# A new order of the calls within a unit's slot on five queues

**Profiler page.** One profiled execution on the slowest core, in us unless ns is written; L12 is line 12 of the kernel. 1 busy time (PEld: TensorE's weight loads), 2 busy tenths in 40 slices (PEclk: granted clock), 3 DMA queues, 4 the chain that ended last, 5 costly groups with the idle time before them and its releaser, 6 DMA issues.

```text
span 967.6 us, 31762 instructions; the slowest of 8 cores (949.6 to 967.6 us)
## 1 busy us (share of the span) xinstructions
PE 784.4 (81%) x11036; PEld 468.7 (48%) x11036; DVE 608.2 (63%) x993; ACT 586.3 (61%) x1231; POOL 353.4 (37%) x328
## 2 busy tenths in 40 slices
PE   2287898976788788988889888898889888898884
PEld 1112332322456555655556555555556565565552
DVE  4396576711565676765767756677766757676552
ACT  0302655556566676867767776676858666676732
POOL 9101231222433553354433544335434344333220
PEclk9656999999699899989999999999989999998997
DMA  3352021200464455455444555345554453444320
GB/s 87 87 65 73 2 43 31 65 16 1 128 174 131 125 172 144 122 141 165 131 128 125 160 156 157 104 117 142 164 154 118 139 157 106 128 121 133 102 52 14
DMA packets 80275, 105.97 MB, mean 110 GB/s; under 512 B 14040, under 2 KB 55912, under 8 KB 79864
## 3 DMA queue, kind: packets, MB, share of 16 engines
q1 hardware_dynamic: 80120, 103.93, 39.5%
HBM read 24.32 MB, written 1.71 MB: 27 GB/s over the span
## 4 chain that ended last, share of the span: by engine, by line
PE 27%; issue 11%; ACT 10%; DMA 9%; SPq 7%; DVE 7%; POOL 2%; ACTq 1%; DVEq 0%; POOLq 0%
DMA swp<-raw 6%; SPq L724 4%; PE pqk L1142 4%; PE pqk L1229 4%; PE pqk L1150 4%; PE pscore L1166 3%; DMA rinv<-rinvc 3%; PE pout L1211 2%; ACT sq L1015 2%; DVE qkn L881 1%; ACT rinvc L1027 1%; PE py L1221 1%; PE pturn L1182 1%; POOL prob L819 1%; ACT raw L1011 1%
## 5 line engine op out<-in xcount | busy, mean ns | idle before, releaser
L819 POOL TENSOR_TENSOR prob<-prob,rec 128x320 f32<-128x320 f32 x96 | 89.1, 928 | 318.9 <-DVE rec L899 318.9
L815 POOL TENSOR_TENSOR rot<-rot,swp 128x640 f32<-128x640 f32 x96 | 149.9, 1561 | 91.2 <-DVE swp L872 91.2
L872 DVE TENSOR_TENSOR rot<-raw,table 128x640 f32<-128x640 f32 x96 | 98.7, 1028 | 86.9 <-ACT raw L1016 86.6
L429 ACT ACTIVATE a_work<-a_pS 128x640 f32<-128x640 f32 x128 | 88.3, 704 | 106.9 <-PE a_pS L481 104.9
L872 DVE TENSOR_TENSOR swp<-swp,table 128x640 f32<-128x640 f32 x96 | 85.5, 891 | 71.6 <-DMA swp<-raw 71.1
L1011 ACT ACTIVATE raw<-pqk,scales 128x320 f32<-128x320 f32 x96 | 50.6, 527 | 94.6 <-PE pqk L1142 94.5
L1150 PE MATMUL pqk<-sq,consts 128*64 128x320 f32 x384 | 77.2, 476 | 34.8 <-ACT sq L1015 34.5
L376 DVE TENSOR_REDUCE a_halfmax<-a_pG 128x1 f32<-128x512 f32 x120 | 79.4, 687 | 39.2 <-PE a_pG L462 37.5
L881 DVE SCALAR_TENSOR_TENSOR qkn<-rinv,rot 128x640 f32<-128x640 f32 x96 | 89.0, 927 | 12.4 <-DMA rinv<-rinvc 11.3
L310 POOL TENSOR_TENSOR a_diag<-a_work,a_misc 128x128 f32<-128x128 f32 x80 | 36.4, 454 | 160.6 <-ACT a_work L429 157.0
L1211 PEld LDWEIGHTS pout<-probt,vals_past 64*64 64x64 f32 x1152 | 59.0, 135 | 48.7 <-issue 48.7
(11 more groups left out here) (164 smaller groups left out, 1843.6 us busy)
## 6 DMA issues: line engine op xcount, KB each, us to landing
swp<-raw SPq DMA_DIRECT2D x192, 160.0 KB, 2.2
rinv<-rinvc SPq DMA_DIRECT2D x384, 80.0 KB, 2.2
vals_past<-vals_own SPq DMA_DIRECT2D x24, 384.0 KB, 4.6
raw_w<-in_w_qk SPq DMA_DIRECT2D x24, 256.0 KB, 3.0
raw_w<-in_w_v SPq DMA_DIRECT2D x12, 256.0 KB, 3.6
wo<-in_w_oB SPq DMA_DIRECT2D x24, 128.0 KB, 2.5
vals_past<-vals_own SPq DMA_DIRECT2D x24, 128.0 KB, 2.4
w<-in_w SPq DMA_DIRECT2D x6, 384.0 KB, 3.6
```

The lines of the kernel that those rows point to most:

```text
L429: nc.scalar.activation(prob[:, n % NPROB, :].rearrange("p (c n) -> p c n", c=C), chunks((pS0, pS1)[n % 2]), ACT.Exp, scale=SCALE_A).then_i ...
L815: nc.gpsimd.tensor_tensor(rot[:, u % 2, :, :], rot[:, u % 2, :, :], swp[:, u % 2, :, :], ALU.add).then_inc(rotated, 1)
L819: nc.gpsimd.tensor_tensor(prob[:, u % 2, 0:NB, :], prob[:, u % 2, 0:NB, :], rec[:, u % 2, :].rearrange("p (b o) -> p b o", o=1).broadcast_ ...
L872: nc.vector.tensor_tensor(dst[:, u % 2, :, :], src[:, u % 2, :, :], table[:, which:4:2, cols], ALU.mult).then_inc(done, 1)
```

**Starting point.**

- time, median of 3 runs: 984.63 us (977.88 to 984.73)
- profiled execution, its own time: 969.2 us
- span of the slowest core in it: 967.6 us (cores 949.6 to 967.6)
- TensorE busy: 784.4 us (81%)
- VectorE / ScalarE / GpSimd busy: 608.2 / 586.3 / 353.4 us
- granted TensorE clock, mean of that core: 0.92
- chain that ended last, by engine: PE 27%, issue 11%, ACT 10%, DMA 9%, SPq 7%, DVE 7%, POOL 2%

**Task.**

```python
for i in range(DEPTH):                                   # DEPTH = 6
    x = attn_layer(shift_tokens(x), Wqkv[i], q_scale[i], k_scale[i], Wo[i]) + x
    x = ffn_layer(shift_tokens(x), ln_g[i], ln_b[i], W1[i], b1[i], W2[i], b2[i]) + x
...
# attn_layer: 16 heads of 64, windows of 32 keys and the 32 before them
    q = l2norm(q) * qs
    k = l2norm(k) * ksc
    q = q * cos * scale + rotate_half(q) * sin * scale
    k = k * cos * inv + rotate_half(k) * sin * inv
    out = local_attention(q, k, v)
    return out.transpose(0, 2, 1, 3).reshape(b, n, INNER) @ Wo
# ffn_layer: layer norm, two halves of W1, exact gelu gate, W2
    xn = (x - mu) / jnp.sqrt(var + 1e-05) * g + bln
    a, gate = jnp.split(xn @ W1 + b1, 2, -1)
    return a * jax.nn.gelu(gate, approximate=False) @ W2 + b2
```

**Patch.** Every queue gets a new order of its calls within a slot. On TensorE the projection comes first, then the scores, the output projection, the transposes; the gate and upper matmuls of the feed-forward come after the value products. ScalarE copies k and squares ahead of the gates, and takes the logarithm ahead of the exponentials. Four calls are split so that another call can stand between the parts (`take_qk` into `take_k`, `square_qk`, `take_q`; `soften` into `maxima`, `subtract`; `denominators` loses `reciprocals`), and two waits on `squared` are added, because q is now copied after other work.

```diff
@@ sync @@
+                for k in splits_of(s - 2, RING) if s > 1 else ():
+                    load_raw(k)
+                swap(s)
+                if at in (2, 6):
+                    lay_across(f, at // 4)
+                if at in (1, 5):
+                    lay_within(f, at // 4)
...
                 last_denominators(s)
-                swap(s)
+                spread(s)
                 if f % C and at in (0, 3):
                     lay_halo(f, at // 3)
...
-                for k in splits_of(s - 2, RING) if s > 1 else ():
-                    load_raw(k)
@@ gpsimd @@
+                for k in splits_of(s - 1) if s else ():
+                    split_low(k)
                 if older is not None:
                     add_rotated(older)
-                for k in splits_of(s - 1) if s else ():
-                    split_low(k)
@@ vector @@
+                if (f := at_ffn(s, 4)) is not None:
+                    centre(f)
...
-                    soften(soft)
+                    maxima(soft)
+                if (f := at_ffn(s, 3)) is not None:
+                    mid_stream(f)
+                if soft is not None:
+                    subtract(soft)
                 if new is not None:
                     rotate(new, 0)
-                if (f := at_ffn(s, 3)) is not None:
-                    mid_stream(f)
                 if (f := at_ffn(s, 7)) is not None:
                     next_stream(f)
+                if (f := at_ffn(s, 7)) is not None and f + C < NF:
+                    split_tokens(f + C)
                 if older is not None:
                     normalise(older)
-                if (f := at_ffn(s, 7)) is not None and f + C < NF:
-                    split_tokens(f + C)
                 if soft is not None:
                     denominators(soft)
-                if new is not None:
-                    rotate(new, 1)
-                if (f := at_ffn(s, 4)) is not None:
-                    scale_by_deviation(f)
                 if (f := at_ffn(s, 6)) is not None:
                     for j in range(NJ):
                         hidden(f, j)
+                if soft is not None:
+                    reciprocals(soft)
+                if (f := at_ffn(s, 4)) is not None:
+                    scale_by_deviation(f)
...
+                if new is not None:
+                    rotate(new, 1)
@@ scalar @@
-                if (f := at_ffn(s, 4)) is not None:
-                    square(f)
+                if new is not None:
+                    take_k(new)
+                if new is not None:
+                    square_qk(new)
                 if (f := at_ffn(s, 5)) is not None:
                     gain(f)
                 if (f := at_ffn(s, 6)) is not None:
                     gates(f)
                 if new is not None:
-                    take_qk(new)
+                    take_q(new)
                 if ending is not None:
                     take_turned(ending)
+                if (f := at_ffn(s, 4)) is not None:
+                    square(f)
                 if at_ffn(s, 6) is not None:
                     nc.scalar.preload_act_table_set(EXP_LN_SET)
+                if new is not None:
+                    logarithm(new)
                 if soft is not None:
                     exponentials(soft)
                 if new is not None:
-                    logarithm(new)
+                    invert(new)
                 if fills > 0:
                     take_values(n, pq)
-                if new is not None:
-                    invert(new)
                 if (f := at_ffn(s, 4)) is not None:
                     inverse_deviation(f)
-                if at_ffn(s, 5) is not None:
-                    nc.scalar.preload_act_table_set(GELU_SET)
                 if ending is not None:
                     take_out(ending)
+                for k in splits_of(s):
+                    split_high(k)
                 if fills > 1:
                     take_values(n + 1, px)
-                for k in splits_of(s):
-                    split_high(k)
+                if at_ffn(s, 5) is not None:
+                    nc.scalar.preload_act_table_set(GELU_SET)
@@ tensor @@
+                if new is not None:
+                    project_qk(new)
                 if soft is not None:
                     score(soft)
-                if new is not None:
-                    project_qk(new)
+                if leaving is not None:
+                    project_out(leaving)
                 if (f := at_ffn(s, 7)) is not None:
                     down(f)
                 if ending is not None:
                     turn(ending)
-                if leaving is not None:
-                    project_out(leaving)
                 if new is not None:
                     sum_squares(new)
...
                 if fills > 0:
+                    pe.wait_ge(squared, s + 1)
                     pe.wait_ge(raw_ready, 2 * s + 2)
                     project_values(n, pq)
-                if (f := at_ffn(s, 5)) is not None:
-                    pregate(f, 0)
+                if (f := at_ffn(s, 3)) is not None:
+                    mean(f)
                 if (f := at_ffn(s, 4)) is not None:
                     variance(f)
+                if ending is not None:
+                    values(ending)
                 if ending is not None and (at_ffn(s, 5) is not None or at_ffn(s, 6) is not None):
                     pe.wait_ge(taken, ending + 1)
+                if (f := at_ffn(s, 5)) is not None:
+                    pregate(f, 0)
                 if (f := at_ffn(s, 5)) is not None:
                     for j in range(1, NJ):
                         pregate(f, j)
                 if (f := at_ffn(s, 6)) is not None:
                     for j in range(NJ):
                         upper(f, j)
-                if ending is not None:
-                    values(ending)
                 if fills > 1:
                     project_values(n + 1, px)
-                if (f := at_ffn(s, 3)) is not None:
-                    mean(f)
```

More of the change, by code:

```diff
@@ L769, in _ @@
                 f, at = s // NP, s % NP
+                for k in splits_of(s - 2, RING) if s > 1 else ():
[5 more added lines that the diff above has]
+                    lay_within(f, at // 4)
+                l, at = s // (C * NP) + 1, s % (C * NP) - NP
                 last_denominators(s)
-                swap(s)
+                spread(s)
                 if f % C and at in (0, 3):
                     lay_halo(f, at // 3)
[L774 to L779, removed]
                 if l < L and at >= 0:
@@ L882, in normalise, with maxima, subtract @@
                                                ALU.min, ALU.mult).then_inc(qk_ready, 1)
-            def soften(u):
+            def maxima(u):
                 dve.wait_ge(scored, u + 1)
                 nc.vector.tensor_reduce(negm[:, u % 2, :], two(score_view), axis=AX.X, op=ALU.max, negate=True).then_inc(max_ready, 1)
+            def subtract(u):
                 dve.wait_ge(max_ready, u + 1)
@@ L897, in denominators, with reciprocals @@
                 nc.vector.tensor_reduce(den[:, u % 2, :], prob[:, u % 2, 0:NB, :], axis=AX.X, op=ALU.add).then_inc(den_ready, 1)
+            def reciprocals(u):
                 dve.wait_ge(den_ready, u + 1)
@@ L942, in _ @@
                     nc.vector.tensor_tensor(last, last, rec_a[:, :, :], ALU.mult).then_inc(normed, 1)
-                if (f := at_ffn(s, 4)) is not None:
-                    centre(f)
                 if soft is not None:
-                    soften(soft)
+                    maxima(soft)
[3 more added lines that the diff above has]
+                    subtract(soft)
                 if new is not None:
                     rotate(new, 0)
-                if (f := at_ffn(s, 3)) is not None:
-                    mid_stream(f)
                 if (f := at_ffn(s, 7)) is not None:
                     next_stream(f)
+                if (f := at_ffn(s, 7)) is not None and f + C < NF:
+                    split_tokens(f + C)
                 if older is not None:
                     normalise(older)
-                if (f := at_ffn(s, 7)) is not None and f + C < NF:
-                    split_tokens(f + C)
                 if soft is not None:
                     denominators(soft)
-                if new is not None:
-                    rotate(new, 1)
-                if (f := at_ffn(s, 4)) is not None:
-                    scale_by_deviation(f)
                 if (f := at_ffn(s, 6)) is not None:
@@ L1002, in _, with take_k @@
                 split_high(k)
-            def take_qk(u):
+            def take_k(u):
                 act.wait_ge(projected, 2 * u + 1)
@@ L1011, in take_qk, with square_qk @@
                 nc.scalar.activation(raw[:, u % 2, 1, :], pk[:, 0:CH], ACT.Copy, scale=scales[:, l, 1:2]).then_inc(raw_ready, 1)
+            def square_qk(u):
                 act.wait_ge(projected, 2 * u + 2)
@@ L1015, in take_qk, with take_q @@
```

(57 more changed lines are left out.)

**Outcome.** New time over old: 0.9496, so faster.

| | before | after |
|---|---|---|
| time, median of 4 runs | 981.25 us (976.83 to 984.73) | 947.56 us (927.03 to 963.80) |
| ratio of the times, with its interval | | 0.9496 (0.9369 to 0.9623) |
| span of the cores in the profiled execution | 949.6 to 967.6 us | 902.8 to 925.5 us |
| first to last projection, median of 8 cores | 672.7 us | 620.4 us |

In two of the four executions after, the cores of one die ran at a granted clock of 0.81 to 0.86, so the ratio leaves these two out and rests on the 927.03 and 933.81 us of the others. Of 981.25 us that ratio is 49.5 us, with an interval of 37 to 62 us.

What follows compares the result with a forecast made beforehand. TensorE was taken to set the pace, but not alone, losing time to waits inside a slot. Three waits cost about 74 us, two thirds counted as gained: 984.6 less 50 is 935 us, range 900 to 976.

Steps and rivals of the forecast that it cites:

- Two thirds of the 74 us: TensorE's waits for squares, normalised q and k, and divided probabilities cost about 74 us over 96 units; 50 us counted as gained.
- the squares were to be ready: TensorE's sum of squares: 40 score matmuls and the output projection after the projection cover its wait, 22.5 us between 480 and 720 us.
- the gates that no longer stand ahead of the squares: ScalarE's queue: the gates no longer precede the squares; no separate size given.
- The waits for q and k were mostly to vanish: TensorE's scores: start about 1.1 us later, inverse norms leave ScalarE before value copies; most of 23.7 us (480 us window) vanishes.
- Two things were to give time back: Normalisation behind the token split and hidden products behind late uppers return some gain; only two thirds counted, no separate sizes.
- The split of the next tokens: Last slot of a chunk: normalisation stands behind the token split and gives some gain back; no separate size.
- The hidden products: Feed-forward on TensorE: hidden products stand behind late uppers and give some gain back; no separate size.
- The strongest way to the other side: Projection waits about 0.9 us for output copies' bank; every slot: 86 us, about 1000 us total; slower by over 1%: 0.10.

**Why the prediction was right in size and wrong in some of its steps.**

The change was forecast at 50 us and a time of 935 us; the ratio of 0.9496 (0.9369 to 0.9623) to 981.25 us is 49.5 us. The main cause of the measured gain: the projection now stands ahead of the scores on TensorE, and ScalarE takes k and the squares ahead of the feed-forward's calls, so two waits of TensorE in the layers, 34.5 us for the squares and 36.2 us for the normalised q and k, fell to 2.1 and 6.9 us. The new orders of these two queues alone bring the layers from 672.7 to 642.1 us, measured from the first to the last projection; the orders of VectorE, GpSimd and SyncE bring the rest, to 620.4 us. Neither half does it alone: with only TensorE's new order the layers took 664.5 us, with all but TensorE's new order 693.6, with all but the exchange of projection and scores 676.4.

- Two thirds of the 74 us that three waits cost (squares, normalised q and k, divided probabilities) were counted as gained. On the two cores compared (core 1 before, core 0 after) the three went from 77.7 to 9.0 us, so they fell by more. New waits took part of it back: the value products wait 13.1 us for the copies of the transposes, the projection 8.2 us for the split of the next tokens, the transposes 6.9 us for the gates (0.7 before). Net, TensorE's idle time fell by 41.5 us there and by 39.5 us in the median of eight cores, less than the 50 forecast.
- The sum left out TensorE's pace, and this was its missing term. TensorE's busy time in the layers fell by 12.4 us in the median (16.5 on the cores compared, about 1 us of it score matmuls outside the window), while the granted clock rose from 0.94 to 0.98. In the kernel before, a wait of 1.90 us for the squares was followed by 4 us at a mean granted clock of 0.71, in which part of the matmuls ran at 1.2 GHz; four matmuls behind it took 1.26 us instead of 0.76. That 49.5 us came out so close to 50 is therefore in part luck: pace that was not forecast made up for idle time that fell short, and the interval of the ratio, 37 to 62 us, is wide.
- With the scores and the output projection standing between projection and sum of squares, the squares were to be ready. This step failed as it was put: it counted on TensorE's place alone. With the projection ahead of the scores and nothing else changed, the wait for the squares was still 25.2 us, in 20 waits of up to 3.2 us instead of 64. Of these 22.8 us come directly behind a call of the feed-forward on ScalarE, its gain or its square, that itself waited for VectorE's centred values, with k and the squares behind it in the queue. The same with ScalarE's old order put back in the whole change: the square waited 25.8 us and TensorE 27.0 us, 21.6 of them right behind it. The prediction named the gates that no longer stand ahead of the squares, which in the kernel before were ahead of only 3.2 of the 34.5 us, and gave ScalarE's order no part of the sum; it is worth 32.0 us of the 52.
- The waits for q and k were mostly to vanish because the scores start later and because the inverse norms leave ScalarE ahead of the value copies. The second half failed. With ScalarE's old order put back in the whole change the scores waited 7.6 us, about as little as in the whole change. With scores ahead of the projection and all else new they waited 44.8 us, and with the projection ahead of the scores and nothing else changed 9.5 instead of 36.2. It is the later place of the scores that does it.
- Two things were to give time back. The split of the next tokens did, though by holding up the projection at the head of the slot (8.2 us): none of the seven waits of the scores for q and k on core 0 came behind it. The hidden products did not: TensorE waited 3.7 us for them before, and the core read after shows no such wait. The copies of the transposes, which cost the most, were not foreseen.
- The strongest way to the other side was the projection waiting in every slot for the bank that the output copies free, 86 us. It came as 4 waits, 4.4 us, on the core compared and as one of 0.6 us on the slowest. The reason given, that value, gate or upper matmuls mostly stand between, was argued and not tried by itself.

What stays open is how the 21.7 us that the orders of VectorE, GpSimd and SyncE add to the other two divide among them, and how much of the pace hangs on which wait: with TensorE's new order alone idle time fell by 12.4 us and busy time rose by 5.3 us.

**What to carry to other kernels.**

A call that waits for a slow partner at the head of an in-order queue delays all that stands behind it, so look for its second end: here, with ScalarE's old order put back, 21.6 of the 27.0 us that TensorE waited for the squares came right behind ScalarE's own waits for centred values. In a software pipeline over several queues the order of one queue is worth little before its partners' orders fit it: here TensorE's brought 8 us alone, all five together 52 us, and all but TensorE's cost 21 us. When a wait of TensorE is priced, look at the granted clock in the stretch behind it, and where it is lower there, put the slower matmuls into the sum.

**What the hardware showed that was not expected.**

VectorE's rotation got slower where GpSimd worked beside it. The view of line 872 in the kernel after, core 0 (min, median and max ns):

```profile
L872 DVE TENSOR_TENSOR rot<-raw,table x96: 815/1236/2172, 246.5 to 866.5; 128x640 f32<-128x640 f32 x96
```

Before, on core 1, the median was 827 ns. The timeline of that core:

```profile
401.66 1.53 POOL L815 TENSOR_TENSOR rot<-rot,swp 128x640 f32<-128x640 f32 x1
402.37 1.50 DVE L872 TENSOR_TENSOR rot<-raw,table 128x640 f32<-128x640 f32 x1
...
407.27 1.55 POOL L815 TENSOR_TENSOR rot<-rot,swp 128x640 f32<-128x640 f32 x1 [1.10 <-DVE swp L872]
408.71 0.81 DVE L872 TENSOR_TENSOR rot<-raw,table 128x640 f32<-128x640 f32 x1
```

The first rotation starts while GpSimd's addition runs and ends 0.68 us after it (403.87 and 403.19); the second starts 0.11 us before the addition ends (408.82) and takes 0.81 us. This holds throughout: on this core 74 of the 96 rotations start while a GpSimd instruction runs, and all of them end 0.67 to 0.72 us after that instruction, however early they started; the other 22 take 0.81 to 0.83 us. In the kernel before 45 of the 96 started so on core 1. On the slowest core of each profile the 96 rotations took 98.7 us before and 116.8 us after. The Trainium skill, "SBUF — State Buffer", section "Who interferes with whom", says that a VectorE instruction with two SBUF inputs contends with a GpSimd instruction that reads SBUF; the trace agrees. What it cost the kernel was not tried; in three of the seven waits of the scores for q and k on this core (2.4 of 6.9 us) the normalisation starts right at the end of a rotation of 1.92 to 2.09 us.

Branch A starts late on some cores. In the profile after, the same small VectorE instruction of the layer norm, on core 0:

```profile
7.13 2.69 DVE L319 TENSOR_SCALAR a_mean<-a_mean 128x8 f32<-128x8 f32 x1
```

and on core 5, the slowest:

```profile
6.44 17.07 DVE L319 TENSOR_SCALAR a_mean<-a_mean 128x8 f32<-128x8 f32 x1
```

It ends at 9.8 us on the one and at 23.5 us on the other, and the first projection comes 13 us later (256.3 and 243.2 us). In the eight profiles it ends at 9.8 us on 58 cores and at 23.5 us on six: this one, and five in three of the experiments, none in the kernel before. Why is not shown. The instruction lies ahead of all that the change touches, and 13 us are more than 1% of the slowest core's time, so the layers were compared by their own stretch. It is in the measured time, though: in the profiled execution after, the late core took 925.5 us and the other seven 902.8 to 914.5 us.
